# Writing out all 32 steps of a software-pipelined graph network instead of looping over four at a time

## The edit

`steps` becomes one Python loop over all bodies, so that every engine's program is straight code with constants in its waits and addresses. Waits for the loads of constants, which stood in every written-out body, now stand only in bodies below 2. The other edits drop the cases for a `k` that is a register.

```diff
         def steps(eng, body):
             def peeled(k):
                 body(k, k // 2, k % 4, {ahead: 1 <= k + ahead <= NG for ahead in range(-3, 6)})
-            always = {ahead: True for ahead in range(-3, 6)}
-            for k in range(-4, 4):
-                peeled(k)
-            with eng.Fori(1, NG // 4 - 1) as j:
-                for s in range(4):
-                    body(j * 4 + s, j * 2 + s // 2, s, always)
-            for k in range(NG - 4, NG + 4):
+            for k in range(-4, NG + 4):
                 peeled(k)
...
         def wait(eng, sem, n):
-            if not isinstance(n, int):
-                eng.wait_ge(sem, n)
-            elif n > 0:
+            if n > 0:
                 eng.wait_ge(sem, min(n, NG))
...
-                    if isinstance(k, int):
+                    if k < 2:
                         pe.wait_ge(S["w1_sum"], 1)
```

More of the change, by code:

```diff
@@ L238, in mask_cols @@
         def mask_cols(g):
-            return mask_sb[:, g * G:(g + 1) * G] if isinstance(g, int) else mask_sb[:, bass.ds(g * G, G)]
+            return mask_sb[:, g * G:(g + 1) * G]
         def pair(t, first, apart):
@@ L341, in body @@
             def body(k, u, s, on):
-                if isinstance(k, int) and k == -3:
+                if k == -3:
                     load(0, 0)
@@ L346, in body @@
                     load_constants()
-                if not isinstance(k, int) or -3 <= k < NG - 4:
+                if -3 <= k < NG - 4:
                     load(k + 4, s % 2)
-                if isinstance(k, int) and k == -3:
+                if k == -3:
                     load_weights()
@@ L393, in body @@
                                             ALU.add).then_inc(S["x2b_done"], 1)
-                if isinstance(k, int) and k == -1:
+                if k == -1:
                     constants()
@@ L727, in body @@
                     nc.vector.scalar_tensor_tensor(nm0[:], mv0[:, :, 0], -1.0, r0d[:], ALU.mult, ALU.mult).then_inc(S["nm0_done"], 1)
-                if isinstance(k, int) and k == 0:
+                if k == 0:
                     bn_constants()
@@ L825, in body @@
                     dve.wait_ge(S["ot_psum"], k - 1)
-                    if not isinstance(k, int) or u - 1 > 0:
+                    if u - 1 > 0:
                         dve.wait_ge(x_stored[p], (u - 1) * 16)
@@ L836, in body @@
                     nc.vector.tensor_tensor(x2[:], x1[:], sp[:], ALU.add).then_inc(S["x2_done"], 1)
-                if isinstance(k, int) and k == -2:
+                if k == -2:
                     constants()
```

## What the kernel has to compute

```python
h  = adj @ (layernorm(x) @ W0.T) ...                 # layer 0, residual
h  = relu-like(z @ W_self + adj @ (z @ W_neigh)) ... # layer 1
h  = adj @ (layernorm(x) * s) @ W2 + b               # layer 2
# layer 3: 1x1 conv, batch norm, 17-tap conv along the nodes,
# attention from squared distances, and a GRU-like gate
gi = xcat @ w_ih.T ; gh = h @ w_hh.T
out = (1 - z) * n + z * h                            # residual
```

## The kernel as it stood

| what | value |
|---|---|
| time, median of 3 (lowest to highest) | 984.6 us (981.63 to 984.77) |
| profiled execution, time / span | 986.2 us / 984.4 us |
| granted TensorE clock, mean | 0.969 |
| busy: PE / DVE / ACT / POOL | 93% / 85% / 82% / 36% |
| chain that ended last: PE / DVE / ACT / issue | 77% / 8% / 7% / 5% |
| instructions in the records | 20387 |
| instruction queues (q8, q14), moved | 1.05 MB, 0.41 MB |

### Its profile

One profiled execution on the slowest core, in us unless ns is written; L12 is line 12 of the kernel. 1 busy time (PEld: TensorE's weight loads), 2 busy tenths in 40 slices (PEclk: granted clock), 3 DMA queues, 4 the chain that ended last, 5 costly groups with the idle time before them and its releaser, 6 DMA issues.

```text
span 984.4 us, 20387 instructions
## 1 busy us (share of the span) xinstructions
PE 912.5 (93%) x6496; PEld 852.2 (87%) x6496; DVE 832.8 (85%) x3346; ACT 806.3 (82%) x1922; POOL 353.5 (36%) x302
## 2 busy tenths in 40 slices
PE   2479999999999999999999999999999999999995
PEld 2468999999898998989989899889989899999984
DVE  4578999999798898989989799799979799998764
ACT  2547988889877888989978798798888788889864
POOL 3343334333433332433433343333344334332310
PEclk9859999999999999999999999999999999999998
DMA  5000011111001111010111011011101011100000
GB/s 161 0 22 22 23 33 34 33 34 32 14 23 35 33 33 30 16 35 23 33 34 33 14 34 31 25 34 34 33 13 33 24 33 34 33 12 13 11 12 21
DMA packets 53394, 29.00 MB, mean 29 GB/s; under 512 B 2464, under 2 KB 53024, under 8 KB 53152
## 3 DMA queue, kind: packets, MB, share of 16 engines
q1 hardware_dynamic: 53280, 27.55, 9.5%
HBM read 19.15 MB, written 8.39 MB: 28 GB/s over the span
## 4 chain that ended last, share of the span: by engine, by line
PE 77%; DVE 8%; ACT 7%; issue 5%; POOL 1%; SPq 1%; DMA 0%; DVEq 0%; ACTq 0%; POOLq 0%
PE bank_conv L864 10%; PE bank_conv L865 10%; PE bank_conv L866 10%; PE bank_c L857 7%; PE bank_a L857 6%; PE bank_a L851 4%; PE bank_rb L857 3%; PE bank_in L857 3%; PE bank_hn L857 2%; PE bank_rb L957 2%; PE bank_z L864 2%; PE bank_z L866 2%; PE bank_z L865 2%; PE bank_rb L865 2%; PE bank_rb L866 2%
## 5 line engine op out<-in xcount | busy, mean ns | idle before, releaser
L864 PE MATMUL bank_conv<-c_hi,w_hi 128*128 128x264 f32 (+1 forms) x544 | 160.6, 295 | 10.3 <-DVE c_lo L633 10.3
L865 PE MATMUL bank_conv<-c_lo,w_hi 128*128 128x264 f32 (+1 forms) x544 | 158.3, 291 | 0.0
L866 PE MATMUL bank_conv<-c_hi,w_lo 128*128 128x264 f32 (+1 forms) x544 | 158.2, 291 | 0.0
L864 PEld LDWEIGHTS bank_conv<-c_hi,w_hi 128*128 128x128 f32 x544 | 105.1, 193 | 14.1 <-DVE c_lo L633 12.8
L401 POOL TENSOR_TENSOR q<-pin,neg_half 128x4 f32<-128x4 f32 x32 | 36.7, 1146 | 218.0 <-DVE pin L703 218.0
L865 PEld LDWEIGHTS bank_conv<-c_lo,w_hi 128*128 128x128 f32 x544 | 104.9, 193 | 2.6
L866 PEld LDWEIGHTS bank_conv<-c_hi,w_lo 128*128 128x128 f32 x544 | 104.8, 193 | 0.0
L607 DVE BATCH_NORM_STATS2 st<-x 128x6 f32<-128x128 f32 x384 | 83.4, 280 | 17.7 <-issue 16.5
L385 POOL TENSOR_TENSOR rsd<-pind,neg_half 128x8 f32<-128x8 f32 x32 | 53.3, 1665 | 116.2 <-DVE pind L790 116.2
L864 PE MATMUL bank_conv<-cs_hi,w_hi 128*128 128x256 f32 x288 | 85.1, 296 | 9.3 <-issue 9.3
L387 POOL TENSOR_TENSOR rs<-pin,neg_half 128x4 f32<-128x4 f32 x32 | 42.3, 1321 | 124.7 <-DVE pin L831 124.7
(11 more groups left out here) (211 smaller groups left out, 3095.9 us busy)
## 6 DMA issues: line engine op xcount, KB each, us to landing
x_in<-in_x SPq DMA_DIRECT2D x32, 256.0 KB, 2.9
adj_in<-in_adj SPq DMA_DIRECT2D x32, 256.0 KB, 3.2
out<-x SPq DMA_DIRECT2D x32, 256.0 KB, 2.3
w_raw<-in_conv_t SPq DMA_DIRECT2D x1, 1088.0 KB, 6.7
w_raw<-in_ih_t SPq DMA_DIRECT2D x1, 384.0 KB, 6.4
w_raw<-in_hh_t SPq DMA_DIRECT2D x1, 192.0 KB, 6.1
b_bc<-in_rows SPq DMA_DIRECT2D x2, 64.0 KB, 2.9
w<-in_w_t SPq DMA_DIRECT2D x1, 64.0 KB, 2.8
```

What stands on the lines that cost most here:

```text
L864: nc.tensor.matmul(dst, w_hi[:, w], hi, start=start, stop=False)
L865: nc.tensor.matmul(dst, w_hi[:, w], lo, start=False, stop=False)
L866: return nc.tensor.matmul(dst, w_lo[:, w], hi, start=False, stop=stop)
```

## A guess before measuring

Between the ramps TensorE was taken to bound the kernel. Removing five jumps back of 6.8 us each, 34.0 us in all, from 984.6 us gave 950.6 us, range 947 to 959 us; the ramps were to stay unchanged.

## Measured

New time over old: 0.9672, so faster.

With all steps written out the kernel takes 952.1 us (950.69 to 952.26) where it took 984.7 us: the ratio is 0.9672, with a 95% interval of 0.9649 to 0.9694. That is 32.6 us less. The profiled executions differ by 34.0 us, 986.2 against 952.17 us, with spans of 984.4 and 950.4 us.

The account below looks back on a forecast made before the run.

Parts of the forecast that it names:

- The pauses are the jumps: In the loop, VectorE's five waits (16.5 us) and TensorE's five (9.3 us) before a body's first operation were taken for jumps back.
- The pace inside a pass, 27.42 us a step: From body 25 to 29, the second-layer product on bank_a starts 109.69 us apart, 27.42 us a step, with TensorE full.
- The price is 34.0 us, 6.8 us a jump: Bodies 2 to 25: 23 steps took 664.64 us, against 630.7 us at 27.42 us each; five jumps cost 34.0 us.
- Pauses cost more than their length: Around VectorE's pause in the loop the granted clock fell to 0.94 and TensorE waited, so cost exceeds the pauses' 25.8 us.
- Constants in place of registers bring nothing: In the loop's bodies, constants for registers gain nothing more, as TensorE is already full within a pass.
- Straight code might stall at each step: Newly fetched straight code stalling 6.8 us at each of 23 steps would give about 1,107 us; slower by over 0.3%: 0.03.
- The jumps that count are VectorE's and TensorE's: In the loop, VectorE's 16.5 us and TensorE's 9.3 us of pauses don't overlap, about 48 us apart: 25.8 us.

## Review

### Why the prediction was right

The prediction of 950.6 us (947 to 959) was near the measured 952.1 us, and its main cause held: **the time was lost at the loop's five jumps back, and the written-out kernel has none.** With the same loop and the same registers, but one jump in place of five, the kernel took 957.2 us against 984.7 and 952.1 us. That is 5.1 us for one jump and 32.6 us for five.

- *The pauses are the jumps.* Right. In the kernel before, VectorE branched at 264.6 us and came to its next instruction at 268.5 us; TensorE's branch took 4.15 us. The pauses of 16.5 and 9.3 us are absent after the change.
- *The pace inside a pass, 27.42 us a step, is what straight code reaches everywhere.* Right: 27.43 us a step after the change, with TensorE busy 29.00 of 29.00 us at full clock.
- *The price is 34.0 us, 6.8 us a jump, read from the pace and not from the pauses' 25.8 us.* Right in the trace: the same stretch lost 33.8 us and the profiled executions 34.0 us. The sum then took 34.0 us off the median of 984.6 us, though the execution in which it was read had taken 986.2 us. 986.2 - 34.0 is 952.2 us, and 952.1 us was measured. This step was off by 1.5 us.
- *Pauses cost more than their length, through waiting and the clock.* Right in kind. With TensorE alone looping, one pause of 2.00 us was followed by 6.6 us at a granted clock of 0.74, with eight matmuls in 1.91 us in place of 1.06 us; three other pauses brought no lower clock.
- *Constants in place of registers bring nothing.* Right: with registers kept in all 24 bodies and one jump left, 27.5 of the 32.6 us were gone; what registers can cost lies within the 5.1 us left, beside that one jump.
- *Straight code might stall at each step on fetching new code.* It does not: the queues carry 1.28 MB of instructions in place of 1.46 MB, and no wait of that kind above 0.2 us is left on VectorE.
- *The jumps that count are VectorE's and TensorE's, and their pauses add up to 25.8 us.* Right for the kernel before, where ScalarE's jumps took at most 0.3 us. It is no property of these two engines: with both of them written out and ScalarE, GpSimd and SyncE left in the loop, ScalarE's jumps took 2.4 to 2.6 us, ScalarE stood still for 5.5 us at the five of them, and the kernel took 958.0 us, 5.9 us more than with all written out. Nor do the engines' shares add up: with VectorE alone written out 20.0 us of the cost stayed, with TensorE alone written out 13.3 us.

The rival that any jump back costs this much fell: five jumps over a few instructions on VectorE and on TensorE, put into the written-out kernel, left it at 951.8 us, with branches of at most 74 and 239 ns. The jumps that cost are those in which instructions are fetched: in the traces of all kernels with the long loop, 41 jumps took 2.4 us or more, and in each of them a packet of instructions started 0.7 to 1.5 us behind the branch, and in the 49 jumps over a pass that took 0.35 us or less none did, but for one. That the fetch fills the whole of a long jump is not shown. GpSimd, whose pass is short (302 instructions over the whole kernel), jumped in at most 0.3 us everywhere.

The Trainium skill, page "Advanced Engine Details and Errata", section ISA Cache, says that an engine holds its instructions in two lines of 256 and that TensorE has four times that room. The small jumps and GpSimd's agree with it, with 0.3 us at most. TensorE's records make 1,624 instructions a pass of four bodies (6496 matmuls and as many weight loads, over 32 steps), which by an estimate from that page's figures would fit into its room of 2,048; the trace has 3.9 us for its jump all the same, with a packet of instructions in each of the five, and the measurement decides.

### What to carry to other kernels

A pause of a few microseconds for nothing that the profile shows, ahead of a body's first operation and once per pass, can be a loop's jump: look up the loop's own line for the time from the branch to the first instruction at the top, and the queues of instructions for a packet between the two. Price it from the pace of steps with and without a jump rather than from the pause, and take it off the execution in which it was read. Where one engine is full, fewer and longer passes get nearly all of the gain: two passes of twelve bodies came within 5.1 us of the program without a loop.

### What the runs showed that was not expected

- The same jump has different prices. ScalarE's took 0.3 us in the kernel before and 2.7 us with TensorE written out, with the same loop body; VectorE's took 3.9 and 3.1 us. ScalarE's jumps can thus cost 5.9 us over the kernel in one program and nothing in another: in the first a packet of instructions comes at each of them, in the second none. Where the loop lies in the program differs between these kernels; whether that decides about the fetch was not tried.
- TensorE's branch keeps its sequencer for 3.9 us, and TensorE stands still for about 2 us of it, since queued matmuls go on. Two of TensorE's jumps over a whole pass took 0.23 us and cost no pause; no packet of instructions came in them.
- Instruction traffic fell with a program of twice as many bodies, from 1.46 to 1.28 MB.
